# Transformer block on one core: fewer zero products ahead of the tokens, another order before the second shared sums, and GpSimd copies for the last tokens

**Trace summary.** How to read it: one execution, slowest core, us unless ns; L and a number is a source line. 1 busy time by engine, 2 the same in 40 slices (tenths; PEclk the granted TensorE clock), 3 DMA queues, 4 the chain that set the end, 5 groups by cost and what they waited for, 6 DMA issues and landing times.

```text
span 316.7 us, 12231 instructions
## 1 busy us (share of the span) xinstructions
PE 309.5 (98%) x5345; PEld 243.1 (77%) x5345; DVE 221.5 (70%) x374; ACT 159.7 (50%) x295; POOL 59.8 (19%) x135
## 2 busy tenths in 40 slices
PE   8999999999999999999999999999999999999994
PEld 6678988886998888998879898896554655677752
DVE  2133899957676687666786678646898778787885
ACT  3033650336545554545635755454648658556731
POOL 0000003405512332312332122200401101110100
PEclk9999999999999999999999999999999999999998
DMA  7999886010000000000000002300000042010012
GB/s 271 391 364 377 370 305 258 2 36 4 2 2 5 2 2 4 3 3 2 4 2 4 2 2 64 79 2 2 0 2 2 2 135 72 33 35 2 33 35 66
DMA packets 8039, 23.62 MB, mean 75 GB/s; under 512 B 1668, under 2 KB 4268, under 8 KB 6964
## 3 DMA queue, kind: packets, MB, share of 16 engines
q1 hardware_dynamic: 6948, 21.72, 19.0%
q10 hardware_dynamic: 1040, 1.14, 1.1%
HBM read 20.73 MB, written 2.13 MB: 72 GB/s over the span
## 4 chain that ended last, share of the span: by engine, by line
PE 91%; DVE 5%; ACT 2%; issue 1%; DVEq 0%; ACTq 0%
PE bank L931 91%; DVE s_t L587 1%; DVE s_t L709 1%; ACT s_t L406 1%; DVE x_t L682 1%; DVE swp L749 0%; ACT w_t L432 0%; ACT q_sb L419 0%; DVE e_c L753 0%; DVE o_ln L923 0%; ACT h L455 0%; DVE x_t L688 0%; PE bank L1460 0%; DVE warm L570 0%; DVE o_ln L871 0%
## 5 line engine op out<-in xcount | busy, mean ns | idle before, releaser
L432 ACT ACTIVATE w_t<-bank 128x512 f32<-128x512 f32 x63 | 34.3, 595 | 40.5 <-PE bank L931 40.5
L840 DVE SCALAR_TENSOR_TENSOR h2w<-bank,nb,w_bc 128x512 f32<-128x512 f32 x64 | 44.8, 745 | 7.4 <-PE bank L931 6.8
L931 PE MATMUL bank<-x_sb,a_w 64*64 64x256 f32 (+1 forms) x832 | 45.9, 371 | 0.0
L634 DVE TENSOR_TENSOR o_sb<-bank,dup 128x512 f32<-128x512 f32 x64 | 41.1, 684 | 4.5 <-PE bank L931 4.1
L931 PEld LDWEIGHTS bank<-x_sb,a_w 64*64 64x64 f32 x832 | 37.3, 133 | 7.7 <-issue 0.7
L931 PE MATMUL bank<-h,w_s 64*64 64x512 f32 x256 | 38.3, 595 | 0.3 <-ACT h L455 0.3
L310 POOL TENSOR_TENSOR g_sb<-g_sb,st_sb 128x64 f32<-128x64 f32 x60 | 19.2, 320 | 100.8 <-DVE st_sb L606 39.7
L931 PE MATMUL bank<-x_t,w_s 64*64 64x512 f32 x256 | 37.5, 591 | 0.0
L455 ACT ACTIVATE h<-bank,scb 128x512 f32<-128x512 f32 x32 | 24.9, 777 | 25.1 <-PE bank L931 24.9
L931 PE MATMUL bank<-s_t,q_w 64*64 64x256 f32 x512 | 37.2, 381 | 0.0
L406 ACT ACTIVATE s_t<-bank 64x256 f32<-64x256 f32 x24 | 14.7, 611 | 41.4 <-PE bank L931 41.2
(11 more groups left out here) (132 smaller groups left out, 447.4 us busy)
## 6 DMA issues: line engine op xcount, KB each, us to landing
x_sb<-in_x SPq DMA_DIRECT2D x8, 1152.0 KB, 8.7
x_sb<-in_x SPq DMA_DIRECT2D x8, 896.0 KB, 12.5
w_bc<-w_dram SPq DMA_DIRECT2D x4, 512.0 KB, 6.9
result<-o_ln SPq DMA_DIRECT2D x7, 256.0 KB, 2.2
wg<-in_L_tok_W SPq DMA_DIRECT2D x1, 306.0 KB
e_nat<-in_L_attn_E ACTq DMA_DIRECT2D x2, 128.0 KB, 12.4
g_bc<-in_L_ffn_g ACTq DMA_DIRECT2D x1, 256.0 KB, 14.4
s_bc<-in_L_ffn_v ACTq DMA_DIRECT2D x1, 256.0 KB, 14.9
```

What stands on the lines that cost most here:

```text
L432: nc.scalar.activation(dst, bank[w_bank[j]][:, :].rearrange("p (k h t) -> p k h t", k=2, h=HP), ACT.Copy).then_inc(w_done, 1)
L634: nc.vector.tensor_tensor(o_sb[:, hh % 2, h2, :].rearrange("p (a t) -> p a t", t=CH), bank[p_bank[h2]][:, :].rearrange("p (a t) -> p a t", ...
L840: nc.vector.scalar_tensor_tensor(h2w[:, n % 2, j, ep, :], bank[z2_bank(s, j)][:, :], nb2[:, ep:ep + 1], w_bc[:, ep, cols], ALU.max, ALU.mu ...
L931: return nc.tensor.matmul(o, lhs_t, rhs, start=start, stop=stop, skip_group_check=True)
```

**Timings so far.**

- time before, median of 3 (lowest, highest): 318.58 us (318.47, 319.29)
- the profiled execution's own time: 318.57 us
- its span in the profile: 316.7 us
- TensorE matmul busy (PE): 309.5 us, 98%
- VectorE busy (DVE): 221.5 us, 70%
- ScalarE busy (ACT): 159.7 us, 50%
- GpSimd busy (POOL): 59.8 us, 19%
- chain that ended last: PE 91%, DVE 5%, ACT 2%

**Computes.**

```python
# x (8, 64, 128, 64); h has 8 x 1024 tokens of 64 features
h = tok(x, W)            # patches of 16 (stride 8, edge pad), rfft, real and imaginary parts @ W.T
h = layernorm(h + attn(h, Q, E))
h = layernorm(h + ffn(h, Wr, br, W1, b1, g1, be1, m1, v1, W2, b2, g2, be2, m2, v2, Wo, bo))

def attn(s, Q, E):       # 8 heads, causal, linear
    qs = einsum('bti,hij->bhtj', s, Q)
    Omega = einsum('bhtj,buj->bhtu', qs, s) * tril
    es = einsum('hij,buj->bhui', E, s)
    return einsum('bhtu,bhui->bti', Omega, es)

def ffn(x, ...):         # 8 experts, all applied, weighted by a softmax over the batch mean
    h = relu(bn1(einsum('bfd,edh->bfeh', x, W1) + b1))
    h = relu(bn2(einsum('bfeh,ehk->bfek', h, W2) + b2))
    y = einsum('bfeh,ehd->bfed', h, Wo) + bo
    return einsum('bfed,fe->bfd', y, w)
```

**Modification.** TensorE issues three zero products for four at the very front, and one for four ahead of the tokens. States, norm transpose and E products stand ahead of the second shared sums (`both_patches(1)`) and the odd patches. For the last unit of tokens ScalarE and VectorE write one partition half each, and GpSimd copies to the other. ScalarE copies `par`, and has the last unit whole ahead of the next queries; VectorE copies `e_c` ahead of `add_shared`, and its two reciprocals move.

```diff
@@ -158,8 +158,8 @@
         fills, q_dup, w1_dup, w2_dup, w2_ready = sem("fills"), sem("q_dup"), sem("w1_dup"), sem("w2_dup"), sem("w2_ready")
         a_mm, a_act, a_dve, pad_done = sem("a_mm"), sem("a_act"), sem("a_dve"), sem("pad_done")
         tok_mm, t_act, t_dve = sem("tok_mm"), sem("t_act"), sem("t_dve")
-        a_sum_done, both_mm, both_done, even_mm, t_add, t_copy, odd_dif, even_dif = [
-            sem(n) for n in ("a_sum_done", "both_mm", "both_done", "even_mm", "t_add", "t_copy", "odd_dif",
+        a_sum_done, both_mm, both_done, even_mm, t_add, t_copy, last_copy, odd_dif, even_dif = [
+            sem(n) for n in ("a_sum_done", "both_mm", "both_done", "even_mm", "t_add", "t_copy", "last_copy", "odd_dif",
                              "even_dif")]
         e_mm, e_done, par_mm, par_done, bn_sqrt, bn_step = (sem("e_mm"), sem("e_done"), sem("par_mm"), sem("par_done"),
                                                             sem("bn_sqrt"), sem("bn_step"))
@@ -337,6 +337,12 @@
             nc.gpsimd.memset(bo2[:, :], 0.0).then_inc(fills, 1)
             nc.gpsimd.memset(gate[:, :, :], 0.0).then_inc(fills, 1)
             pool.wait_ge(fills, 6)
+            for j in range(2):
+                pool.wait_ge((t_act, t_dve)[j], NU)
+                for c in range(2):
+                    nc.gpsimd.tensor_copy(unit_rows(PAIRS - 1, 1, j, c, 1 - c), unit_rows(PAIRS - 1, 1, j, c, c)).then_inc(
+                        last_copy, 1)
+                    pool.wait_ge(last_copy, 2 * j + c + 1)
             add_states(1)
             pool.wait_ge(s2_done, 1)
             pool.wait_ge(w2_loaded, 16)
@@ -398,16 +404,16 @@
                 act.dma_start(dst[:, :, :], a.partition_broadcast(128)).then_inc(bc_loaded, 16)
             act.dma_start(br_sb[:, :], br.partition_broadcast(128)).then_inc(bc_loaded, 16)
 
-            def tokens(u, blocks=(0, 1)):
+            def tokens(u):
                 p, half = UNIT_PAIRS[u // 2], u % 2
                 act.wait_ge(tok_mm, 2 * u + 1)
-                for c in blocks:
-                    for dst in range(2):
+                for c in range(2):
+
+                    for dst in (c,) if u == NU - 1 else range(2):
                         last = nc.scalar.activation(unit_rows(p, half, 0, c, dst),
                                                     bank[unit_bank(u)][ROWS[c], 0:GT].rearrange("p (n v) -> p n v", n=4),
                                                     ACT.Copy)
-                if blocks[-1] == 1:
-                    last.then_inc(t_act, 1)
+                last.then_inc(t_act, 1)
 
             def queries(m, xx):
                 a = 2 * m + xx
@@ -476,6 +482,9 @@
             queries(0, 0)
             tokens(3)
             queries(0, 1)
+            act.wait_ge(par_mm, 1)
+            nc.scalar.activation(par[:, :, :].rearrange("p n e -> p (n e)"), bank[par_bank][:, 0:NPAR * EP],
+                                 ACT.Copy).then_inc(par_done, 1)
             for j in range(2):
                 act.wait_ge(both_mm, j + 1)
                 nc.scalar.activation(m_sb[:, j, :], bank[BOTH_BANK + j][:, 0:GT], ACT.Copy).then_inc(both_done, 1)
@@ -485,14 +494,11 @@
                 last = nc.scalar.activation(bn_tmp[:, n, :], par[:, 5 * n + 4, :], ACT.Sqrt, bias=eps_bn[:, :])
             last.then_inc(bn_sqrt, 1)
             tokens(4)
-
-            tokens(NU - 1, (0,))
+            tokens(5)
 
             for m in range(NG):
                 if m + 1 < NG:
                     queries(m + 1, 0)
-                    if m == 0:
-                        tokens(NU - 1, (1,))
                 else:
                     act.wait_ge(bn_step, 7)
                     hidden1(0)
@@ -719,17 +725,17 @@
                 at = slice(EP * half, EP * half + EP)
                 nc.vector.reciprocal(s2_bc[:, at, :], s2_bc[:, at, :]).then_inc(s2_rec, 1)
 
+            reciprocal_roots(0)
             odd_differences(0)
-            reciprocal_roots(0)
             tokens(3)
             odd_differences(1)
-            dve.wait_ge(par_mm, 1)
-            nc.vector.tensor_copy(par[:, :, :].rearrange("p n e -> p (n e)"),
-                                  bank[par_bank][:, 0:NPAR * EP]).then_inc(par_done, 1)
             even_differences()
             states(0)
             token_rows(1)
-            reciprocal_roots(1)
+            dve.wait_ge(e_mm, 1)
+            for var in range(2):
+                last = nc.vector.tensor_copy(e_c[:, var, :, :].rearrange("p h d -> p (h d)"), bank[q_bank[var]][:, 0:GT])
+            last.then_inc(e_done, 1)
             add_shared(0)
             add_shared(1)
 
@@ -748,12 +754,9 @@
             nc.vector.tensor_copy(swp[0:64, :, :], scb[64:128, :, 0, :])
             nc.vector.tensor_copy(swp[64:128, :, :], scb[0:64, :, 0, :]).then_inc(bn_step, 1)
             nc.vector.tensor_scalar(nb2[:, :], scb[:, 1, 1, :], -1.0, None, ALU.mult).then_inc(bn_step, 1)
-            dve.wait_ge(e_mm, 1)
-            for var in range(2):
-                last = nc.vector.tensor_copy(e_c[:, var, :, :].rearrange("p h d -> p (h d)"), bank[q_bank[var]][:, 0:GT])
-            last.then_inc(e_done, 1)
             tokens(4)
             mask_scores(0, 0)
+            reciprocal_roots(1)
             tokens(5)
 
             def output_weights():
@@ -936,7 +939,7 @@
                     mm(bank[unit_bank(1)][:, 0:columns], warm[:, 0:128], warm[:, 0:columns])
 
             pe.wait_ge(warm_zeroed, 1)
-            keep_clock(4, 256)
+            keep_clock(3, 256)
             pe.wait_ge(wg_loaded, 16)
             for i in range(2):
                 for k in range(4):
@@ -1025,6 +1028,8 @@
                 else:
                     pe.wait_ge(t_act, 2 * UNIT_PAIRS.index(p) + 2)
                     pe.wait_ge(t_dve, 2 * UNIT_PAIRS.index(p) + 2)
+                if p == PAIRS - 1:
+                    pe.wait_ge(last_copy, 4)
 
             def queries(m, xx):
                 c, p = m // PAIRS, m % PAIRS
@@ -1202,7 +1207,7 @@
                         last = mm(bank[at[q]][ROWS[j], 0:FT // 2], bo2[ROWS[q], :], gate_t[ROWS[q], hf, :])
                 last.then_inc(wbo_mm, 1)
 
-            keep_clock(4, 256)
+            keep_clock(1, 256)
             pe.wait_ge(a_act, 2)
             pe.wait_ge(a_dve, 2)
             tokens(0)
@@ -1219,16 +1224,12 @@
             pe.wait_ge(t_dve, 3)
             both_patches(0)
             queries(0, 1)
-            both_patches(1)
+
             state_and_rows(0)
             pe.wait_ge(par_loaded, 16 * NPAR)
             pe.wait_ge(q_done, 4)
             nc.tensor.transpose(bank[par_bank][:, 0:NPAR * EP], par_rows[:, :],
                                 ident[0:NPAR * EP, 0:NPAR * EP]).then_inc(par_mm, 1)
-
-            pe.wait_ge(t_act, 4)
-            pe.wait_ge(t_dve, 4)
-            odd_patches()
 
             pe.wait_ge(e_loaded, 32)
             pe.wait_ge(par_done, 1)
@@ -1238,6 +1239,11 @@
                         last = mm(bank[q_bank[var]][ROWS[half], D * hp:D * hp + D], e_nat[ROWS[var], hp, half ^ var, :],
                                   c_mat[ROWS[var], :])
             last.then_inc(e_mm, 1)
+            both_patches(1)
+
+            pe.wait_ge(t_act, 4)
+            pe.wait_ge(t_dve, 4)
+            odd_patches()
             even_patches()
             tokens(4)
             tokens(5)
```

**Predicted.** TensorE, busy for 98% of the span, was taken to bound the kernel. The terms -1.3 + 1.0 - 0.5 - 0.6 summed to about -1.4 us, giving 317.1 us, range 315.9 to 318.7.

**Effect.** Change in run time: +0.89%.

| | before | after |
|---|---|---|
| median (lowest to highest), us | 318.48 (317.7 to 319.29), 6 executions | 321.10 (320.56 to 322.13), 6 executions |
| ratio | | 1.0089, 95% interval 1.0075 to 1.0104 |
| profiled execution / its span, us | 318.57 / 316.7 | 320.82 / 318.9 |

What follows compares the result with a forecast made beforehand.

Steps and rivals of the forecast that it cites:

- TensorE bounds the kernel: Whole kernel: TensorE busy for 98% of the span, so the change pays only by its own stream plus 0.5 and 0.4 us waits.
- Fewer zero products give 1.3 us: Front: tokens start near 8.2 us instead of about 10.8, at half rate until the clock rises; about 1.3 us gained.
- The new order costs 1.0 us of new waits: After the first shared sums: lost cover and the earlier reciprocal add 1.0 us of waits (tokens, transpose, `par` copy).
- 0.5 and 0.6 us of old waits go: TensorE: 0.5 us of old wait removed; later the 0.4 us wait for `w_t` and 0.2 us of smaller ones go.
- The two shown waits: TensorE up to 110 us: 0.5 us in front of the odd-patch products, 0.4 us for the first `w_t`; both forecast to go.
- the 0.1 us that the sum gave for all of the order: New order's terms in the sum: 1.0 us of new waits against 0.5 and 0.6 us of old waits removed.
- GpSimd's four copies stay off the path: Last token unit: GpSimd's four copies, an estimated 2 us, end before pair 3 is needed.
- The way to the slower side: First token unit: clock rises only after it, about 14 us instead of 7; near 322 us; slower by over 0.3%: 0.11.

**Why the prediction was wrong.**

317.1 us was predicted and 321.1 us came, outside the range of 315.9 to 318.7. The main cause: an earlier start of the tokens released the loads of x for the shared pair 1.8 us earlier, these crowded out a 4 KB load (`br_sb`) on ScalarE's queue, which landed at 37.2 instead of 33.4 us, and ScalarE's square root waited for it only because it shares a semaphore with the load that the root reads. In the changed order VectorE's reciprocal stood behind that root, and behind the reciprocal the odd differences and the token copies that TensorE needs for the state products. With a semaphore of its own for the root's load, and nothing else altered, the changed kernel took 317.0 us instead of 321.1: the joint wait cost about 4 us (ratios to before 0.9956 and 1.0089).

Point by point ("front" is all that comes before VectorE's first copy of token rows, "stretch" the time from there to TensorE's second group of `inter` products):

- **TensorE bounds the kernel, so only its own stream and its waits count.** This held, with one thing more to count: TensorE's busy time fell by 1.1 us, and the kernel still lost, since its waits grew by more and its clock fell behind them.
- **Fewer zero products give 1.3 us, less than the 2.6 us taken out, as the tokens start at half clock.** The mechanism held in this pair of traces: the tokens started 3.0 us earlier, ran at half rate until the clock rose at 10.4 us, near the old moment, and the first copy of token rows came 1.8 us earlier. That the rise fell at the old moment was luck. In the six traces with three and one zero products it lay between about 5 and 12 us, and the first copy of token rows between 30.7 and 33.6 us (34.4 before).
- **The new order costs 1.0 us of new waits.** This is the step that failed. It counted the copies that lost their cover and the reciprocal's own 1.74 us, and put the wait of the reciprocal for ScalarE's root, and of the root for its loads, at nothing, as if both would move earlier with the tokens. The root's real limit was the landing of `br_sb`, which had only 2.3 us of slack before (33.35 against 35.61 us) and moved the other way, by 3.9 us. The new waits came to 3.7 us (3.3 ahead of the state products, 0.4 for the `par` copy), and behind them the granted clock was 0.50 for 3.4 us. With a semaphore of its own for the root's load the new waits were 0.4 us ahead of the norm transpose and 0.4 us for the `par` copy, near the 1.0 us of the sum, and the clock stayed up. The stretches of the changed kernel and of this one, 42.3 and 38.2 us, differ by 4.1 us; the waits are 2.9 us of that, and the other 1.2 us is an estimate of what the slower clock cost.
- **0.5 and 0.6 us of old waits go.** The two shown waits went. By the traces without the joint wait, the new order is worth 0.38 us in the stretch, and loses 0.2 us behind it; a net of 0.1 to 0.2 us, close to the 0.1 us that the sum gave for all of the order. The medians don't confirm it: with the fewer zero products and the root's own semaphore the new order took 317.0 us and the old one 316.2 us, with overlapping intervals.
- **GpSimd's four copies stay off the path.** They took 2.7 us instead of an estimated 2 and held nobody in the trace.
- **The way to the slower side was a clock that rises late.** That wasn't it: the clock rose on time and fell later, behind the new wait, which the prediction had not priced. In the trace where it rose latest, at 12.15 us with the shorter front, the first copy of token rows still came 0.8 us earlier than before. The price was also added up wrongly: 7 us more for the first unit less 2.6 us, 4.4 us on top of 318.6, is near 323 us and not 322.

The pieces add up by the two traces: -1.77 us to the first copy of token rows, +3.73 us in the stretch, +0.24 us behind, 2.2 us in all, as the spans say (318.9 less 316.7).

How much of the 4 us is order, and how much is load? With the fewer zero products alone, in the old order, the load was as late (37.8 us), and the kernel took 317.9 us; with the root's own semaphore added, 316.2 us. So the joint wait costs 1.7 us in the old order and about 4 us in the new. Most of the difference is the place of the reciprocal: with it moved back behind the first odd differences, and nothing else altered, the changed kernel took 318.1 us, 3 us less, at the same late landing. In its trace the state products began 4.9 us behind the landing and not 6.9, by just the 2.0 us of the odd differences.

That the loads of x make `br_sb` late is shown: with these loads alone held back from 23.2 to 25.5 us it landed at 32.8 us, and the kernel took 317.0 us. This median has a wide interval (ratio 0.9940 to 1.0004), but it lies clear of the changed kernel's 1.0075 to 1.0104. By the profile's queue rows from 24 to 28 us, before and then after, ScalarE's queue (q10) moved 0.38 MB and 0.29 MB, beside 1.17 and 1.34 MB of SyncE's (q1):

```profile
q1 hardware_dynamic: 187, 1.17, 73.9%
q10 hardware_dynamic: 297, 0.38, 27.2%
```

```profile
q1 hardware_dynamic: 206, 1.34, 81.5%
q10 hardware_dynamic: 207, 0.29, 20.4%
```

The total moves little (388 and 411 GB/s), and ScalarE's queue gets less of it. The Trainium skill ("DMA: Bandwidth & Descriptors", "Queues, rings and completion order") says that each DMA engine takes turns between the queues that have work, packet by packet. The trace agrees as far as the shares of the queues go, 27.2% and 20.4% of the engines' time for ScalarE's; single turns are not in these rows.

**What to carry to other kernels.**

When a change makes a stage earlier, list the transfers which that stage releases, and what else is in flight then; compare each load's landing with the first wait for it, and don't trust a slack of 2 us: here a load moved by 3.9 us. A wait should name only the load that is read: one semaphore over three loads made a root wait for the last of them, a small one at the tail of a full queue. And before an instruction is moved ahead on an engine, ask what it waits for in the worst case: here the odd differences and token copies behind the reciprocal all inherited its wait of 5.0 us.

**What the runs showed of the hardware.**

- **The moment at which TensorE's clock rises differs between executions of the same opening.** With four and four zero products it was about 10.8 us in one trace and before 6.3 us in another (the second eight took 3.1 or 1.6 us of weight loads). With three and one it was at about 5, 8.9, 9.9, 10.4, 10.9 and 12.2 us in six traces, by the moment at which the weight loads of four blocks come closer together. The Trainium skill ("TensorE: Matmul & The Clock Gate", "What's actually happening") says that the watch on activity runs free of the kernel's start, and puts the spread at 500 ns either way. The traces agree that the moment varies, with the first matmul at 1.45 us in each; their spread is larger, some 7 us. The profile's clock row reads 9 and the windows 1.00 in all of them: here only the durations told the two levels apart.
- **The clock also fell behind waits that were each under 2 us.** In the changed kernel with the reciprocal moved back, the granted clock went to 0.50 at about 42.6 us, behind waits of 0.5 and 1.8 us that ended at 38.7 and 41.6 us, in the midst of one of 0.4 us. In the kernel before with the shorter front, 0.4 us and, 5.8 us later, 1.9 us left it at 1.00. The fall can cost more than a wait: in the changed kernel with the old front it lasted until 49.8 us, and the stretch was 1.7 us longer than in the changed kernel (43.99 against 42.28 us) with only 0.5 us more of waiting.
- **The kernel before has slower executions too.** Six of its 31 beside the experiments took 319.3 to 320.3 us at a mean granted clock of 0.990 to 0.992, the others 317.7 to 318.9 us at 0.996 to 1.00. Whether these are the ones with an early front isn't shown, as no trace of one was taken.
